# Narrow attention layers: heads' outputs and row maxima turned on VectorE in 32x32 blocks, out-projection in 2 chunks

## What was changed

The maxima of a group are negated and split while they stand as columns (128x16), and brought to rows by four VectorE transposes in 32x32 blocks. VectorE transposes bank 7 itself, by 32x32 blocks, into a tile with the queries on the partitions: each block has the 16 outputs of one head and its sum beside them. It inverts the sums, multiplies, puts two groups side by side and transposes back, which gives 128 full rows. ScalarE's copy, TensorE's three kinds of turns and the spread reciprocals go, and the out-projection has 2 chunks. The core of the diff:

```diff
     STATS_AT, SCALED_AT, FILLED_AT = LEAD + 10, LEAD + 14, TILES + 2
...
-            sp.wait_ge(*S.at("zeroed", 1))
-            wo_v = io[tag + "wo"].rearrange("(g j d) n -> j d g n", j=GH, d=HD)
+            wo_v = io[tag + "wo"].rearrange("(c k j d) n -> j k d c n", k=2, j=GH, d=HD)
             for j in range(GH):
-                sp.dma_start(wo[j * 2 * HD:j * 2 * HD + HD, :, :], wo_v[j]).then_inc(S["late"], 16)
-
-        def late_gpsimd(pool):
-            nc.gpsimd.memset(wo[:, :, :], 0.0).then_inc(S["zeroed"], 1)
+                for k in range(2):
+                    row = (2 * j + k) * HD
+                    sp.dma_start(wo[row:row + HD, :, :], wo_v[j, k]).then_inc(S["late"], 16)
...
         def max_rows_in(sp, gg, done):
-            sp.wait_ge(*S.at("max_part2", done))
+            sp.wait_ge(*S.at("max_turned", GH * done))
             for k in range(2):
                 sp.dma_start(qs[k_max + k:k_max + k + 1, gg * GH:(gg + 1) * GH, :],
-                             mrow[:, k, :]).then_inc(S["max_rows"], 16)
+                             mrow[k::2, :, :]).then_inc(S["max_rows"], 16)
             sp.wait_ge(*S.at("max_rows", 32 * done))
 
...
         def take_max(dve, n, done):
             dve.wait_ge(*S.at("max_filled", done))
-            h, t = n // TT, n % TT
-            nc.vector.tensor_reduce(mx[:, h // GH, t, h % GH:h % GH + 1], max_bank(n), AX.X,
+            nc.vector.tensor_reduce(mx[:, n // GT, n % GT:n % GT + 1], max_bank(n), AX.X,
                                     ALU.max).then_inc(S["max_taken"], 1)
 
-        def make_max_rows(dve, of, done):
-            dve.wait_ge(*S.at("maxT_filled", done))
+        def max_high(dve, gg, done, taken):
+            dve.wait_ge(*S.at("max_taken", taken))
+            if done > 1 or S.batch:
+                dve.wait_ge(*S.at("max_turned", GH * (done - 1)))
+            nc.vector.tensor_scalar(mcol[:, :, 0], mx[:, gg, :], -1.0, None, ALU.mult).then_inc(S["max_high"], 1)
+
+        def max_low(dve, gg, done):
+            dve.wait_ge(*S.at("max_high", done))
+            nc.vector.scalar_tensor_tensor(mcol[:, :, 1], mx[:, gg, :], -1.0, mcol[:, :, 0],
+                                           ALU.mult, ALU.subtract).then_inc(S["max_low"], 1)
+
+        def max_turn(dve, done):
+            dve.wait_ge(*S.at("max_low", done))
             if done > 1 or S.batch:
                 dve.wait_ge(*S.at("max_rows", 32 * (done - 1)))
-            nc.vector.tensor_scalar(mrow[:, 0, :], of[0:GH, :], -1.0, None, ALU.mult).then_inc(S["max_part1"], 1)
-            dve.wait_ge(*S.at("max_part1", done))
-            nc.vector.scalar_tensor_tensor(mrow[:, 1, :], of[0:GH, :], -1.0, mrow[:, 0, :],
-                                           ALU.mult, ALU.subtract).then_inc(S["max_part2"], 1)
+            cols = mcol[:, :, :].rearrange("p n k -> p (n k)")
+            for a in range(GH):
+                nc.vector.transpose(mrow[:, a, :], cols[2 * GT * a:2 * GT * (a + 1), :]).then_inc(S["max_turned"], 1)
+
+        def early_max(dve, n, done, taken):
+            take_max(dve, n, taken + n + 1)
+            if n == GT:
+                max_high(dve, 0, done, taken + GT)
+            if n == GT + 1:
+                max_low(dve, 0, done)
+            if n == GT + 2:
+                max_turn(dve, done)
...
-        def max_transposes(pe, gg, to):
-            for t in range(TT):
-                last = nc.tensor.transpose(to[0:GH, t * P:(t + 1) * P], mx[:, gg, t, :], ident[:, :])
-            last.then_inc(S["maxT_filled"], 1)
...
         def vector_batch(dve, b, F):
             more, more2, x_b = about(b)
+            def turn(gg):
+                dve.wait_ge(*S.at("av", TT * (gg + 1)))
+                if gg >= 2:
+                    dve.wait_ge(*S.at("normed", gg - 1))
+                nc.vector.transpose(o_q[:, gg % 2, :, :].rearrange("p b r -> p (b r)"), bank[7]).then_inc(S["turned"], 1)
+
             def normalise(gg):
-                dve.wait_ge(*S.at("oT", gg + 1))
-                dve.wait_ge(*S.at("head_filled", gg + 1))
-                nc.vector.tensor_tensor(oT[:, gg, :], oT[:, gg, :], bank[gg % 2],
-                                        ALU.mult).then_inc(S["oT_norm"], 1)
-
-            def invert_sums(gg):
-                dve.wait_ge(*S.at("sum_filled", gg + 1))
-                nc.vector.reciprocal(rec[:, gg, :, :], sum_cols(gg)).then_inc(S["rec"], 1)
-
-            def spread_rec(groups):
-                dve.wait_ge(*S.at("rec", groups.stop))
-                nc.vector.tensor_copy(rec_rep[:, groups, :, :, :].rearrange("p g t j r -> p (g t j) r"),
-                                      rec[:, groups, :, :].rearrange("p g t j -> p (g t j)").unsqueeze(2)
-                                      .broadcast_to([P, (groups.stop - groups.start) * TT * GH, 2 * HD]))\
-                    .then_inc(S["rec_rep"], 1)
+                dve.wait_ge(*S.at("turned", gg + 1))
+                nc.vector.reciprocal(rec[:, gg, :], o_q[:, gg % 2, :, HD]).then_inc(S["rec"], 1)
+                dve.wait_ge(*S.at("rec", gg + 1))
+                nc.vector.tensor_tensor(o_n[:, gg // 2, :, gg % 2, :], o_q[:, gg % 2, :, 0:HD],
+                                        rec[:, gg, :].unsqueeze(2).broadcast_to([P, QB, HD]),
+                                        ALU.mult).then_inc(S["normed"], 1)
+
+            def turn_back(c):
+                dve.wait_ge(*S.at("normed", 2 * c + 2))
+                nc.vector.transpose(oT[:, c, :], o_n[:, c, :, :, :].rearrange("p b k d -> p (b k d)"))\
+                    .then_inc(S["oT_norm"], 1)
 
             for n in range(LEAD, TILES + GT):
                 if n < TILES:
                     take_max(dve, n, n - LEAD + 1)
+                if n in TURNS_AT:
+                    turn(TURNS_AT.index(n))
+                    normalise(TURNS_AT.index(n))
                 if n == CUR_AT:
                     nc.vector.tensor_copy(cur[:, :], mod[:, b, mod0:mod0 + n_mod]).then_inc(S["cur"], 1)
-                if n % GT == 3 and n > LEAD:
-                    make_max_rows(dve, slot_bank(rows_slot(n // GT - 1)), n // GT - 1)
+                gg = n // GT - 1
+                if n > LEAD and n % GT == 0:
+                    max_high(dve, gg, gg, GT * (gg + 1) - LEAD)
+                if n > LEAD and n % GT == 1:
+                    max_low(dve, gg, gg)
+                if n > LEAD and n % GT == 2:
+                    max_turn(dve, gg)
                 if F and n == STATS_AT:
                     F.stats(dve)
                 if F and n == SCALED_AT:
                     F.scaled(dve)
-            for gg in range(NG - 1):
-                invert_sums(gg)
-            spread_rec(slice(0, NG - 1))
-            for gg in range(NG - 1):
+            turn_back(0)
+            for gg in range(len(TURNS_AT), NG):
+                turn(gg)
                 normalise(gg)
-            invert_sums(NG - 1)
-            spread_rec(slice(NG - 1, NG))
-            normalise(NG - 1)
+            turn_back(1)
             if more:
                 take_qk(dve, 0)
...
-                    take_max(dve, n, LATER + n + 1)
-                    if n == FIRST_ROWS_AT:
-                        make_max_rows(dve, bank[EARLY_MAX_BANK], NG)
+                    early_max(dve, n, NG, LATER)
...
-            def head_out(gg):
-                act.wait_ge(*S.at("av", TT * (gg + 1)))
-                nc.scalar.activation(oT[:, gg, :], bank[7], ACT.Copy).then_inc(S["oT"], 1)
-
...
 
                 gg, k = q // TT, q % TT
                 if k == 0 and gg:
-                    pe.wait_ge(*S.at("oT", gg))
+                    pe.wait_ge(*S.at("turned", gg))
                 if q == 0 and S.batch:
...
-            def sums(gg):
-
-                pe.wait_ge(*S.at("oT", gg + 1))
-                for t in range(TT):
-                    last = nc.tensor.transpose(bank[SUM_BANKS[gg]][:, t * P:(t + 1) * P], oT[:, gg, t * P:(t + 1) * P],
-                                               ident[:, :])
-                last.then_inc(S["sum_filled"], 1)
-
-            def spread(gg):
-
-                pe.wait_ge(*S.at("rec_rep", 1 if gg < NG - 1 else 2))
-                if gg >= 2:
-                    pe.wait_ge(*S.at("oT_norm", gg - 1))
-                for t in range(TT):
-                    rows = rec_rep[:, gg, t, :, :].rearrange("p j r -> p (j r)")
-                    last = nc.tensor.transpose(bank[gg % 2][:, t * P:(t + 1) * P], rows, ident[:, :])
-                last.then_inc(S["head_filled"], 1)
-
-            def project_out(t, groups):
-                for gg in groups:
-                    last = nc.tensor.matmul(psum[:, 2 + t, 0:D], oT[:, gg, t * P:(t + 1) * P], wo[:, gg, :],
-                                            start=(gg == 0), stop=(gg == NG - 1))
-                return last
+            def project_out(t, c):
+                return nc.tensor.matmul(psum[:, 2 + t, 0:D], oT[:, c, t * P:(t + 1) * P], wo[:, c, :],
```

(99 more changed lines are left out.)

## The computation

```python
def _attn(x, Wq, bq, Wk, bk, Wv, bv, Wo, bo):
    B, L, _ = x.shape
    def heads(y):
        return y.reshape(B, L, H, HD).transpose(0, 2, 1, 3)
    q = heads(x @ Wq + bq)
    k = heads(x @ Wk + bk)
    v = heads(x @ Wv + bv)
    scores = jnp.einsum('bhqd,bhkd->bhqk', q, k) / np.sqrt(HD).astype(x.dtype)
    attn = jax.nn.softmax(scores, axis=-1)
    out = jnp.einsum('bhqk,bhkd->bhqd', attn, v)
    out = out.transpose(0, 2, 1, 3).reshape(B, L, D)
    return out @ Wo + bo
h = _ada_ln(x, cond, Wln1, bln1)
x = x + _attn(h, Wq, bq, Wk, bk, Wv, bv, Wo, bo)
h = _ada_ln(x, cond, Wln2, bln2)
mlp = jax.nn.gelu(h @ W1 + b1, approximate=False) @ W2 + b2
return x + mlp
```

## The kernel as it stood

| | before |
|---|---|
| time, median of 3 | 5980.17 us (5980.14 to 5980.99) |
| span of the profiled execution | 5979.2 us |
| PE busy in the span | 5638.8 us (94%) |
| DVE busy | 4312.5 us (72%) |
| ACT busy | 4114.6 us (69%) |
| POOL busy | 2806.3 us (47%) |
| mean granted TensorE clock | 0.991 |

### Its profile

One profiled execution on the slowest core, in us unless ns is written; L12 is line 12 of the kernel. 1 busy time (PEld: TensorE's weight loads), 2 busy tenths in 40 slices (PEclk: granted clock), 3 DMA queues, 4 the chain that ended last, 5 costly groups with the idle time before them and its releaser, 6 DMA issues. The chain is left out here.

```text
span 5979.2 us, 76519 instructions
## 1 busy us (share of the span) xinstructions
PE 5638.8 (94%) x28360; PEld 2996.1 (50%) x28360; DVE 4312.5 (72%) x4700; ACT 4114.6 (69%) x6785; POOL 2806.3 (47%) x2193
## 2 busy tenths in 40 slices
PE   8999999999999998899998999999999999999998
PEld 5545445555555554454544444454444444444445
DVE  5767644434444435667675989989898998989898
ACT  3454545544455543545446989999898999989897
POOL 0000002322222221001012969969696987969697
PEclk8999999999999999999999999999999999999999
DMA  4323221000000004232332111020201102020200
GB/s 134 54 39 58 35 62 14 3 2 3 2 1 2 3 2 57 42 66 42 59 56 50 36 38 46 24 60 29 54 29 47 36 22 61 31 53 31 53 31 22
DMA packets 168740, 222.44 MB, mean 37 GB/s; under 512 B 37169, under 2 KB 104074, under 8 KB 168114
## 3 DMA queue, kind: packets, MB, share of 16 engines
q1 hardware_dynamic: 168370, 217.55, 16.9%
HBM read 152.90 MB, written 30.49 MB: 31 GB/s over the span
## 5 line engine op out<-in xcount | busy, mean ns | idle before, releaser
L2524 DVE TENSOR_TENSOR_SCAN l__h<-l__decay,psum 128x1024 f32<-128x1024 f32 x1024 | 2250.3, 2267 | 53.8 <-ACT l__decay L1972 16.0
L2490 POOL TENSOR_TENSOR l__hc<-l__h,l__c_rep 128x1024 f32<-128x1024 f32 x1016 | 2011.5, 2010 | 92.8 <-DVE l__h L2524 67.2
L1972 ACT ACTIVATE l__decay<-l__dt_rep,l__a_neg 128x511 f32<-128x511 f32 x2048 | 1339.5, 708 | 9.1 <-DVE l__h L2524 9.0
L1982 PEld LDWEIGHTS psum<-ident,l__dtx_B 128*128 128x128 f32 x8192 | 882.7, 141 | 850.6 <-DVE l__h L2524 491.6
L2608 PE MATMUL psum<-l__hc,l__gather 128*64 128x512 f32 x4096 | 1104.6, 617 | 140.0 <-POOL l__hc L2490 139.4
L1982 PE MATMUL psum<-ident,l__dtx_B 128*128 128x128 f32 x8192 | 1119.3, 280 | 35.4 <-DVE l__h L2524 16.2
L1956 ACT ACTIVATE l__dtx_B<-l__dtx_T,l__b_T 128x512 f32<-128x512 f32 x1664 | 1103.5, 709 | 5.8 <-PE psum L1982 3.7
L691 DVE TENSOR_REDUCE l__row_max<-psum 128x1 f32<-128x512 f32 x1024 | 651.0, 683 | 221.4 <-PE psum L706 220.7
L1411 POOL TENSOR_SCALAR l__probs<-l__probs,l__rec 128x512 f32<-128x512 f32 x512 | 348.7, 694 | 886.3 <-DVE l__rec L1407 885.0
L199 POOL TENSOR_SCALAR l__ln_var_eps<-l__ln_mean_var 128x4 f32<-128x4 f32 x56 | 16.1, 287 | 1488.3 <-DVE l__ln_mean_var L185 1488.3
L1039 ACT ACTIVATE l__probs<-psum 128x1024 f32<-128x1024 f32 x512 | 503.7, 1023 | 207.8 <-PE psum L1111 203.2
(11 more groups left out here) (189 smaller groups left out, 6484.2 us busy)
## 6 DMA issues: line engine op xcount, KB each, us to landing
l__c_rep<-l__c_dram SPq DMA_DIRECT2D x512, 128.0 KB, 2.9
l__dt_rep<-l__dt SPq DMA_DIRECT2D x128, 256.0 KB, 5.0
l__parts_dram<-l__parts SPq DMA_DIRECT2D x64, 384.0 KB, 3.4
l__q_stack<-l__parts_dram SPq DMA_DIRECT2D x192, 128.0 KB, 6.3
l__k_stack<-l__parts_dram SPq DMA_DIRECT2D x192, 128.0 KB, 8.8
l__w<-in_l_w SPq DMA_DIRECT2D x6, 1024.0 KB, 7.6
l__gate_rows<-l__gates_dram SPq DMA_DIRECT2D x24, 256.0 KB, 3.2
in_mod_w<-in_mod_w SPq DMA_DIRECT2D x1, 4608.0 KB, 17.6
```

The lines of the kernel that those rows point to most:

```text
L1972: nc.scalar.activation(decay[:, i % DECAYS, s, 1:T], dt_rep[:, w, c, s, 1:T], ACT.Exp, scale=a_neg[:, g, c, s:s + 1]).then_inc(S["decay"], 1)
L1982: last = nc.tensor.transpose(bx_psum(i)[:, s, t * P:(t + 1) * P], dtx_B[:, (k + 1) % 2, t, 2 * c + s, :, :].rearrange("p j d -> p (j d)"), ...
L2490: nc.gpsimd.tensor_tensor(hc[:, i % HCS, :, :], h[:, i % HS, :, :], c_of(i), ALU.mult).then_inc(S["hc"], 1)
L2524: nc.vector.tensor_tensor_scan(both(h[:, i % HS, :, :]), both(decay[:, i % DECAYS, :, :]), both(bx_psum(i)), 0.0, ALU.mult, ALU.add).then_ ...
```

## Timing with the edit

Change in run time: -1.8%.

The changed kernel takes 5871.12 us (median; 5867.41 to 5876.85) against 5980.16 us for the kernel before on the same chip: a ratio of 0.9816, 95% interval 0.9802 to 0.983, or 109 us less. The profiled execution has a span of 5875.0 us.

The account below looks back on a forecast made before the run. The prediction took TensorE to bound the narrow layers' scores, VectorE close behind. Of 9.9 us a batch were TensorE the only bound, 6.5 remain after VectorE takes part back; times 16 is 104 us, giving 5876 us, range 5835 to 5920.

Parts of the forecast that it names:

- the sum: Narrow layers, per batch: 9.9 us gone were TensorE the only bound, 6.5 us after VectorE's share; times 16, 104 us.
- The matmuls of the out-projection: Out-projection on TensorE: records fall from 32 to 16 at about 0.22 us each, so 3.5 us a batch go.
- The transposes: TensorE: twelve groups of transposes (maxima, sums, spread reciprocals) leave, at 0.44 us each, 5.3 us a batch.
- VectorE's cost: VectorE in the scores: turn 0.65 us, 1.3 with reciprocal and product; six small operations per group of maxima 1.1 us.
- the feared case: Turns from PSUM take three times the assumed time, VectorE binds, each batch grows 1 us: 5996 us; slower given 0.02.
- VectorE's share: Stretch of the scores: VectorE's work makes about 28 us, so it gives up about 0.6 us, not 1.8.
- The late row maximum: Scores: the second turn delays the last row maximum, so its store lands late, costing perhaps 1.7 us against 0.47 before.
- ScalarE's copies are worth almost nothing: ScalarE loses 0.6 us per group but was waiting for TensorE, so this brings nothing.
- The end's chain is hidden: End of batch: turn, product and turn back, about 2.3 us, hide behind the out-projection's first half and one Q projection.

## Looking back

### Why the prediction was right, and where not

Forecast were 5876 us with a range of 5835 to 5920; measured were 5871.12 us. The direction and size hold, but one wait was put in the wrong place, the sum does not follow from its terms, and that the total came so close is in part luck.

**The main cause: TensorE issues less.** It bound these layers, so the time of its dropped instructions is the time saved. Per batch the change drops twelve groups of four transposes and eight of sixteen out-projection matmuls. With those eight matmuls put back alone (first half issued three times) the kernel took 5927.55 us, 53 to 56 us more than the change; with eight of the twelve groups put back (on constants, read by nobody) it took 5911.94 us, 38 to 41 us more. With only the row maxima changed on the kernel before, which drops the other four groups and the wait for the max rows, it took 5939.83 us, 41 to 44 us less than before. These are 132 to 141 us, and the change brought 109. The rest is what the work given to VectorE took back, and the second batch shows it: 1.05 us among the scores (27.27 us in place of the 26.22 with only the maxima changed), and behind them 0.76 us in which the values wait for a turn. Taken for all 16 batches that is 29 us.

**The matmuls of the out-projection: right.** Forecast were 3.5 us a batch from sixteen records at 0.22 us. The stretch from the first to the second half fell from 7.88 to 3.55 us, 4.33 us: 3.44 for the matmuls and 0.88 for two groups of transposes.

**The transposes: right, less an overlap.** They were taken at 0.44 us a group, the distance to the next matmul. Put back, eight groups cost 2.72 us a batch by the trace, not 3.52, since TensorE without them waits for exponentials behind the last row scores: 1.1 us a batch in the change, 0.4 us with the eight groups back, 0.14 us in the kernel before. The change makes TensorE so short there that ScalarE (four exponentials in 3.90 us, then 0.27 us idle) sets part of the pace.

**VectorE's cost: right.** A turn of 128x512 from PSUM was taken as 0.65 us and measured 0.712; with reciprocal (0.253) and product (0.425) it is 1.39 us against 1.3 forecast; the feared case, a turn of three times 0.65 us, is out. The six small operations of a group of maxima were put at 1.1 us; 0.172 + 0.173 + 4 x 0.198 = 1.14. The Trainium skill, in "Vector Engine (DVE) Microarchitecture Reference", section 3.8, has the 32x32 transpose at one element per cycle per lane; the trace agrees with a steady stream: 480 columns more (32 to 512, bf16 against f32) took 711 - 198 = 513 ns, about 1.07 ns each. As forecast, VectorE's share limits the stretch of the scores: it won 0.47 us, forecast 0.6, where with only the maxima changed it won 1.52.

**The late row maximum: wrong.** The step said that the second turn delays the last row maximum, so that its store lands late and the transposed scores wait perhaps 1.7 us instead of 0.47. They waited for nothing. The delay itself came true: behind the last pair of row scores the last row maximum ended 1.38 us later than before. The step left out that the change also shortens the path from there: without TensorE's transposes and with small operations in place of two of 0.68 us, the rows were ready 1.36 us behind that maximum, not 2.73. So they were ready as early as before, 4.4 us behind the pair. The price of the turn was paid elsewhere: the next group's values may not write bank 7 until VectorE has turned it, and the turn stood in VectorE's queue behind a row maximum, so the values waited 0.54 and 0.76 us a batch, 20.8 us in all. The second of these waits also moved the moment at which TensorE asks for the rows from 6.4 to 6.96 us behind the pair, and with it went the 0.47 us that the kernel before had waited. With the first two turns of a batch one place earlier the values' wait went, the transposed scores waited 0.41 us for the rows again, and the kernel took 5864.92 us, 7.7 us less than the change: most of the 20.8 us turned into waits for row maxima, exponentials and the rows.

**ScalarE's copies are worth almost nothing: right.** With copies of 128x512 put back at the same places, four per batch, the kernel took 5876.25 us, 3.6 us over the change beside it, where four times 0.6 us would be 38 us. "Nothing" was a little too low: the one copy among the last exponentials costs about 0.4 us a batch of waiting by layer 0's trace.

**The sum was loose, and luck closed it.** The terms as written (9.9 less 1.2 in the stretch of the scores and 1.2 for the store) make 7.5 us a batch, while 6.5 was given. The second batch measured 6.95. The 1.2 us for the store did not come, and the old 0.47 went too. Against that, two waits that no term had took 0.76 us (values for the turn) and 0.9 us (more waiting for exponentials) behind the scores. These misses are of like size and opposite sign.

**The end's chain is hidden: right.** Turn, reciprocal, product and turn back were forecast to hide behind the first half of the out-projection and a projection of Q; they ended 1.2 us before TensorE came to the second half.

### What to carry to other kernels

When one engine bounds a stage, price a change by the distance between the starts of its instructions (0.44 us for four transposes, 0.215 us for an out-projection record), not by the duration of each, and put the dropped ones back one kind at a time to see which counted. Work moved to an engine that is nearly full costs by its busy time (1.05 us of 1.39 came back among the scores) and by its place in that engine's queue: a turn one place later than needed held up a PSUM bank, and one place earlier was worth 7.7 us. When a step is delayed, also ask whether the change shortens the path behind it. And as the bound engine gets shorter, look for who is next: here ScalarE's exponentials began to show at the end of the scores.

### What the runs showed of the hardware

- A VectorE transpose of 128x512 f32 in 32x32 blocks took 712 ns from PSUM and 711 ns from SBUF; one of 32x32 bf16 took 198 ns.
- Small operations were not cheap for their size: an operation on 128x16 took 172 ns and a 32x32 transpose 198 ns, so the four transposes of a group of maxima (0.88 us from the first's start to the last's end) took longer than one turn of 128x512.
- Four TensorE transposes of 128x128 f32 took 272 ns each by their records, but held TensorE for only 0.44 us together, the distance to the next matmul.
